# A graph layer whose adjacency streams through slots: five blocks kept beside the diagonal, 24 slots, products left in PSUM, part of the row sums on ScalarE

## The chip, the cores and the metric

The kernel runs on one core of a Trainium2 chip. The metric is the device time of one execution in microseconds; three runs of the kernel before gave 876.45, 876.23 and 874.97 us. The engines are TensorE (PE; PEld is its weight load), VectorE (DVE), ScalarE (ACT), GpSimd (POOL) and SyncE (SP), whose queue issues nearly all DMAs.

## The reference

What is computed, with N = 8192 nodes and 64 features:

```
h     = relu(layernorm(x))                      # (8192, 64)
A'    = adj + I;  d = rsqrt(A'.sum(axis=1))
A_hat = d[:, None] * A' * d[None, :]            # (8192, 8192)
out   = A_hat @ (h @ W + b)
out   = (out - mean0) * rsqrt(var0 + 1e-5) * gamma + beta   # over the nodes
x + leaky_relu(out, 0.01)
```

All is float32, and `adj` alone is 268 MB. Every row sum is needed before the columns can be scaled: `y[c]`, the scaled features of block c, needs `d` of block c, which needs the whole of row block c of `adj`.

## The kernel before, in words

`adj` is cut into 16 x 16 blocks (g, c) of 512 x 512, each laid out by the host in `adjt` as 128 partitions of 2048 numbers (1 MB, 8 KB a partition). The product of a block, 8 matmuls of 256 columns, adds y[c] times block (g, c) to row g. One SP queue loads the blocks one after another into 19 slots of SBUF; before each load SP waits until the slot's former block has been summed (`summed`) and used (`used`). Queue and engines work through the same list of steps, built by `make_schedule`.

Rows are taken from 0 to 15. In row g the order (`row_order`) is: the blocks left of the diagonal ("lower", c < g) mixed with the far ones (c > g + BAND), then the diagonal, then the BAND = 4 blocks right of it. DVE adds every block of a row into `racc` (two adds of 128 x 1024 a block, the first two blocks of a row in one pair), folds `racc` twice at the row's end into `rs`, and PE reduces `rs` over the partitions (four matmuls, the "degree"). ACT copies the degree, POOL takes the power -0.5 and scales y[g]. Then

- lower blocks have their product as they come, since y[c] of an earlier row is there;
- the diagonal and the BAND blocks right of it stay in their slots until y[c] of their column is ready ("held"), at most 15 blocks at once: 5 of the newest column and 10 of later ones;
- far blocks are summed and dropped, and loaded a second time at the end ("again", 66 blocks), when all y are ready.

In steps of a row, the degree of the row before stands at step `DEG_AT` = 2, and the held products of its column from step `DEFER_AT` = 4 on, one a step. A row has one 128 x 256 accumulator in a bank of PSUM of its own; ACT copies it out when the main chain ends (L381), and rows with "again" blocks use a bank a second time, which DVE adds at the end (L409). DVE then scales the row (L413) and takes its statistics (L415). Layer norm and `h @ W` run in eight chunks, one every four steps, in the first 32 steps; its stages stand between the adds in DVE's program.

Of the kernel before, what the change touches and what calls it, by code (L numbers as in the profile page):

```python
# [24 lines left out]

def row_order(g):


    lower, far = list(range(g)), list(range(g + BAND + 1, G))
    n = len(lower) + len(far)  # L30
    at = {-(-(i + 1) * n // g) - 1: c for i, c in enumerate(lower)}
    first = [at[t] if t in at else far.pop(0) for t in range(n)]
    return first + [g] + list(range(g + 1, min(g + BAND + 1, G)))


def make_schedule():

    steps, uses, chains = [], [], []
    held, main = {}, {}

    def new_chain(g, bank):
        chains.append(dict(g=g, bank=bank, uses=[]))
        return chains[-1]

    def add_use(step, ld, chain):
        u = dict(m=len(uses), load=ld, g=ld["g"], c=ld["c"], chain=chain, step=step["n"])
        uses.append(u)
        chain["uses"].append(u)
        ld["use"] = u
        step["uses"].append(u)  # L50

    def new_step(kind, g, c, t):
        ld = dict(g=g, c=c, kind=kind, n=len(steps), use=None, summed=None)
        steps.append(dict(n=len(steps), kind=kind, g=g, c=c, t=t, load=ld, uses=[], deg=None))
        return steps[-1]

    summed = 0
    for g in range(G):
        main[g] = new_chain(g, g % BANKS)
        deferred = [(r, g - 1) for r in range(g - 1, max(g - 2 - BAND, -1), -1)]  # L60
        for t, c in enumerate(row_order(g)):
            step = new_step("tile", g, c, t)
            ld = step["load"]
            if t >= 1:
                summed += 2
                ld["summed"] = summed
                if t == 1:
                    steps[-2]["load"]["summed"] = summed
            if t == DEG_AT and g >= 1:
                step["deg"] = g - 1  # L70
            if c < g:
                add_use(step, ld, main[g])
            elif c <= g + BAND:
                held[(g, c)] = ld
            if t >= DEFER_AT and deferred:
                rc = deferred.pop(0)
                add_use(step, held[rc], main[rc[0]])
        assert not deferred
    deferred = [(r, G - 1) for r in range(G - 1, G - 2 - BAND, -1)]
    rows = [2] + [g for g in range(G - 2 - BAND, -1, -1) if g != 2]  # L80
    again = [(g, c) for g in rows for c in range(g + BAND + 1, G)]
    again[XT_AT:XT_AT] = [None, None]
    last = {}
    for t, gc in enumerate(again):
        step = new_step("again" if gc else "xt", *(gc or (None, None)), t)
        if t == DEG_AT:
            step["deg"] = G - 1
        if gc:
            g = gc[0]
            if g not in last:  # L90
                last[g] = new_chain(g, (4 - len(last)) % BANKS)
            add_use(step, step["load"], last[g])
        if t >= DEFER_AT and deferred:
            rc = deferred.pop(0)
            add_use(step, held[rc], main[rc[0]])
    assert not deferred and len(uses) == G * G

    loads = [s["load"] for s in steps]
    free_from = {s: -1 for s in range(SLOTS)}
    free_from[SLOTS - 1] = 40  # L100
    occupant = {}
    busy_until = dict(free_from)
    xt = 0
    for ld in loads:
        s = min(busy_until, key=lambda q: (busy_until[q], q))
        assert busy_until[s] < ld["n"], (ld, busy_until)
        ld["slack"] = ld["n"] - busy_until[s]
# [3 lines left out]
        until = ld["n"]  # L111
        if ld["use"] is not None:
            until = max(until, ld["use"]["step"])
        if ld["kind"] == "xt":
            ld["half"] = xt
            xt += 1
            until = len(steps) + 1
        busy_until[s] = until

    chains.sort(key=lambda ch: ch["uses"][-1]["m"])  # L120
    finals = mains = 0
    for k, ch in enumerate(chains):
# [12 lines left out]
        ch["after"] = before[-1] if before else None
    assert finals == G
    return steps, uses, loads, chains


def layer_kernel(nc, x, xt, adjt, w, b, gamma, beta, consts, out):  # L140
# [9 lines left out]
    with ExitStack() as ctx:  # L150
# [54 lines left out]
        def tile(ld):  # L205
            return pool_t[:, ld["slot"]]
# [320 lines left out]
```

## Time and profile before

| | |
|---|---|
| runs, median (range) | 876.23 us (874.97 to 876.45) |
| the profiled execution, own time | 875.32 us |
| its span | 873.5 us |
| PE / DVE / ACT / POOL busy | 558.5 / 664.2 / 49.5 / 50.2 us |
| mean granted TensorE clock | 0.851 |
| moved by DMA | 344.87 MB, mean 395 GB/s |
| blocks loaded | 322 of `adjt`, 2 of `xt` (1 MB each), x 2 MB |

Busy times overlap. The page's slices are a fortieth of the span (21.8 us); a stretch is best read by the GB/s it moved beside the 421 GB/s of a stretch in which the queue never ran dry.

### The profile page before, as it was taken

Reading aid. Unit: us, or ns where it says so; the run is one execution under the profiler, and the core shown is the slowest. Engines: PE = TensorE matmul, PEld = TensorE weight load, DVE = VectorE, ACT = ScalarE, POOL = GpSimd, SP = SyncE. Lnnn points to the kernel's source line nnn. Section 1 sums busy time; section 2 is a strip of 40 time slices with the busy share of each in tenths; the row PEclk is TensorE's granted clock in tenths of the full one; section 3 lists DMA queues with packets and bytes.
Section 4 is the critical chain, followed back from the end, with each engine's and each line's share of the span. In section 5 each row is a group of like instructions: output and inputs, shape, how many; then the busy total and the mean of one; then the engine's idle time right before and its main releaser. Section 6 shows DMA issues by size and latency. Waiting matters only on the chain.

```text
span 873.5 us, 10950 instructions
## 1 busy us (share of the span) xinstructions
PE 558.5 (64%) x4416; PEld 356.3 (41%) x4416; DVE 664.2 (76%) x713; ACT 49.5 (6%) x121; POOL 50.2 (6%) x46
## 2 busy tenths in 40 slices
PE   0214441517382838375857767797989799997783
PEld 0213331304251515253534445454656456664441
DVE  3999999999989899998899899999999612101003
ACT  0101100000000000000000000000000023110002
POOL 0112110000100110000010100010001000000000
PEclk9999556658586969695969798988989989999997
DMA  8999949899999999999999999999999999999993
GB/s 332 421 421 423 420 162 424 354 424 371 398 391 397 412 392 420 395 420 364 410 386 423 377 422 392 421 421 421 420 421 422 419 420 421 420 421 421 420 422 152
DMA packets 50690, 344.87 MB, mean 395 GB/s; under 512 B 5969, under 2 KB 8145, under 8 KB 9169
## 3 DMA queue, kind: packets, MB, share of 16 engines
q1 hardware_dynamic: 49872, 343.95, 95.8%
q8 instruction: 35, 0.57, 0.3%
q10 hardware_dynamic: 768, 0.23, 0.1%
q14 instruction: 15, 0.11, 0.0%
HBM read 342.07 MB, written 2.10 MB: 394 GB/s over the span
## 4 chain that ended last, share of the span: by engine, by line
issue 84%; DVE 10%; POOL 4%; DMA 1%; ACTq 1%; POOLq 0%; ACT 0%; DVEq 0%
DVE racc L441 7%; POOL dinv L248 2%; POOL y L252 1%; DMA bet<-beta_dram 1%; DVE z L503 1%; DVE mean L459 1%; DVE var L468 1%; POOL rstd L244 0%; DVE y L479 0%; DVE tiles L473 0%; DVE tiles L431 0%; ACTq L342 0%; DVE mean L460 0%; DVE racc L446 0%; ACTq L338 0%
## 5 line engine op out<-in xcount | busy, mean ns | idle before, releaser
L275 PE MATMUL acc<-tiles,y 128*64 128x256 f32 x4096 | 502.7, 404 | 157.7 <-DMA tiles<-adjt_dram 152.6
L441 DVE TENSOR_TENSOR racc<-tiles,racc 128x1024 f32<-128x1024 f32 x448 | 526.2, 1230 | 29.9 <-DMA tiles<-adjt_dram 20.7
L275 PEld LDWEIGHTS acc<-tiles,y 128*64 128x64 f32 x4096 | 306.3, 145 | 337.0 <-DMA tiles<-adjt_dram 179.0
L409 DVE TENSOR_TENSOR z<-acc,z 128x256 f32<-128x256 f32 x11 | 4.7, 425 | 120.4 <-PE acc L275 120.4
L303 PE MATMUL m<-cst,tiles 128*128 128x128 f32 x32 | 8.9, 433 | 77.7 <-DVE tiles L474 77.7
L321 PE MATMUL dps<-cst,rs 128*128 128x1 f32 x128 | 22.0, 293 | 56.4 <-DVE rs L449 56.4
L248 POOL TENSOR_TENSOR dinv<-deg,power 128x4 f32<-128x4 f32 x16 | 22.9, 1430 | 548.5 <-ACT deg L370 548.5
L321 PEld LDWEIGHTS dps<-cst,rs 128*128 128x128 f32 x128 | 20.7, 245 | 64.6 <-DVE rs L449 58.9
L441 DVE TENSOR_TENSOR racc<-tiles 128x1024 f32<-128x1024 f32 x32 | 37.8, 1222 | 6.0 <-DMA tiles<-adjt_dram 5.4
L303 PEld LDWEIGHTS m<-cst,tiles 128*128 128x128 f32 x32 | 5.7, 216 | 80.6 <-DVE tiles L474 56.7
L413 DVE TENSOR_TENSOR z<-dps,z 128x256 f32<-128x256 f32 x16 | 6.8, 424 | 28.3 <-ACT z L381 27.9
L350 ACT ACTIVATE spread<-cst,dinv 128x128 f32<-128x128 f32 x64 | 20.4, 390 | 94.6 <-PE dps L285 93.5
L312 PE MATMUL m<-w,tiles 128*128 128x128 f32 x64 | 16.6, 441 | 9.6 <-ACT tiles L365 9.6
L370 ACT ACTIVATE deg<-dps 128x4 f32<-128x4 f32 x16 | 2.8, 172 | 345.7 <-PE dps L321 345.7
L446 DVE TENSOR_TENSOR racc<-racc 128x1024 f32<-128x1024 f32 x16 | 19.6, 1225 | 0.5
L381 ACT ACTIVATE z<-acc 128x256 f32<-128x256 f32 x16 | 6.2, 385 | 243.5 <-PE acc L275 243.5
L244 POOL TENSOR_TENSOR rstd<-var,power 128x8 f32<-128x8 f32 x8 | 14.0, 1745 | 97.6 <-DVE var L469 97.6
L312 PEld LDWEIGHTS m<-w,tiles 128*128 128x128 f32 x64 | 14.2, 327 | 12.8 <-ACT tiles L365 11.1
L459 DVE TENSOR_REDUCE mean<-z 128x8 f32<-128x512 f32 x8 | 5.4, 678 | 14.3 <-DMA bet<-beta_dram 14.3
L431 DVE TENSOR_TENSOR tiles<-tiles,cst 128x128 f32<-128x128 f32 x64 | 14.3, 285 | 1.6 <-DMA tiles<-adjt_dram 0.4
L252 POOL TENSOR_TENSOR y<-y,dinv 128x256 f32<-128x256 f32 x16 | 12.6, 787 | 1.3
L365 ACT ACTIVATE tiles<-m 128x512 f32<-128x512 f32 x8 | 8.8, 1095 | 58.9 <-PE m L303 58.9
(30 smaller groups left out, 94.6 us busy)
## 6 DMA issues: line engine op xcount, KB each, us to landing
tiles<-adjt_dram SPq DMA_DIRECT2D x322, 1024.0 KB, 16.0
z<-x_dram SPq DMA_DIRECT2D x1, 2048.0 KB, 10.5
tiles<-xt_dram SPq DMA_DIRECT2D x2, 1024.0 KB, 25.6
out_dram<-z SPq DMA_DIRECT2D x8, 256.0 KB, 2.1
cst<-consts_dram ACTq DMA_DIRECT2D x1, 160.0 KB, 4.3
w<-w_dram ACTq DMA_DIRECT2D x2, 16.0 KB, 6.1
bias<-b_dram ACTq DMA_DIRECT2D x1, 32.0 KB, 6.4
gam<-gamma_dram ACTq DMA_DIRECT2D x2, 0.2 KB, 7.4
```

Of the source, the lines that this page charges most:

```text
L244: nc.gpsimd.tensor_tensor(rstd[:], var[:], power[:], ALU.pow).then_inc(rstd_ready, 1)
L248: nc.gpsimd.tensor_tensor(dinv[:, g], deg[:, g], power[:, 0:RB], ALU.pow).then_inc(dinv_ready, 1)
L252: nc.gpsimd.tensor_tensor(rows, rows, dinv[:, g].unsqueeze(2).to_broadcast([P, RB, F]), ALU.mult).then_inc(y_ready, 1)
L275: mm = nc.tensor.matmul(bank[F * h:F * (h + 1), 0:HALF], y[:, RB * u["c"] + k, :], tile(ld)[:, k, HALF * h:HALF * (h + 1)], start=first an ...
L303: last = nc.tensor.transpose(m0[:, P * r:P * (r + 1)], xc[:, 2 * r:2 * r + 2, :].rearrange("p b f -> p (b f)"), ident)
L312: last = nc.tensor.matmul(m0[:, P * r:P * (r + 1)], h_t[:, P * r:P * (r + 1)], w2[:], start=True, stop=True)
L321: last = nc.tensor.matmul(dps[:, k:k + 1], rs[:, P * k:P * (k + 1)], ones[:, 0:1], start=True, stop=True)
L350: last = nc.scalar.activation(spread[:, P * k:P * (k + 1)], ident, ACT.Copy, scale=dinv[:, g, k:k + 1])
L431: last = nc.vector.tensor_tensor(at, at, ident, ALU.add)
L441: nc.vector.tensor_tensor(part, tile(ld)[:, 2 * a:2 * a + 2], other[:, 2 * a:2 * a + 2], ALU.add).then_inc(summed, 1)
L446: link(nc.vector.tensor_tensor(racc[:, 0:2], racc[:, 0:2], racc[:, 2:4], ALU.add))
L459: link(nc.vector.tensor_reduce(mean[:].unsqueeze(2), xs, AX.X, ALU.add))
```

## The change

- **Fewer loads.** BAND is 5 and there are 24 slots, so a row has 5 held blocks besides the diagonal and the second pass has 55 blocks in place of 66. At most 21 blocks are held. The room comes from `z`, `spread` and `rs`, which now lie in slots and in `racc`.
- **Far blocks on ScalarE.** What a row has right of its band comes straight from `adj`, row-wise, in pieces (`far_pieces`) of 128 x 2048, 1536, 2 x 1024 or 4 x 512 numbers: 67 DMAs for the 55 blocks. ACT sums each along its rows with `accum_out`; DVE no longer sees them.
- **The row's end.** DVE folds `racc` ahead of the row's last block and adds that block into `rs` in four adds of 128 x 512. The last block comes in two DMAs of 512 KB. Up to row 9 DVE itself adds degree and far sums to `deg`; from row 10 on ACT does it.
- **The diagonal's +1** is four more matmuls of 128 columns of y with the identity; DVE's four small adds are gone.
- **PSUM.** Two rows share a bank, seven banks, and nothing is evacuated between the passes but rows 0 and 1 (`zsave`).
- **Order by readiness.** `make_plan` estimates times with fixed costs and puts PE's products and degrees in the order in which they become ready; it also picks each load's slot, the one that it expects to be free first. The programs that come out are fixed.
- The spread of `d` for the final scaling is made on POOL, copied out of PSUM by ACT, and DVE multiplies from the accumulator.

The core of the diff (L numbers of the changed file in the rows below):

```
-BAND = 4
-SLOTS = 19
-BANKS = 6
+BAND = 5
+SLOTS = 24
+BANKS = 7
+RESTART_BANK = {0: 5, 1: 6}
...
+def far_pieces(g):
+    first, n = g + BAND + 1, G - 1 - BAND - g
+    if n <= 0:
+        return []
+    if n < RB:
+        parts = RB // n if n < 3 else 1
+        return [(k, parts, TS * first, TS * n, 0) for k in range(0, RB, parts)]
+    cuts = -(-n // RB)
+    widths = [n // cuts + (i < n % cuts) for i in range(cuts)]
+    return [(k, 1, TS * (first + sum(widths[:i])), TS * widths[i], i) for k in range(RB) for i in range(cuts)]
...
+    lower, far = list(range(g)), far_pieces(g)
+    lead, far = far[:2], far[2:]
...
+LOAD, TURN, ADD, FOLD, PIECE, PRODUCT, DEGREE, SCALE = 2.49, 2.0, 2.4, 2.0, 2.2, 1.97, 1.3, 3.0
...
+        degs = [u for u in waiting if u["kind"] == "deg" and u["ready"](start) is not None and u["ready"](start) <= start]
+        u = degs[0] if degs else best[2]
...
+        s = min(free_at, key=lambda q: (free_at[q], q))
+        ld["slot"], ld["before"] = s, occupant.get(s)
...
+                if ld["kind"] == "far":
+                    sp.dma_start(piece(ld), piece_of(adj, ld)).then_inc(slot_in[ld["slot"]], 16)
...
+                elif ld["split"] is not None:
+                    src = adjt[ld["g"], ld["c"]]
+                    sp.dma_start(tile(ld)[:, 0:2], src[:, 0:2]).then_inc(slot_in[ld["slot"]], 16)
+                    sp.dma_start(tile(ld)[:, 2:4], src[:, 2:4]).then_inc(split_in, 16)
...
+                    for r in range(parts):
+                        last = nc.scalar.activation(piece(ld)[:, r], piece(ld)[:, r], ACT.Copy,
+                                                    accum_out=farpart[:, g % 2, k + r, at:at + 1])
...
+                            if step["block"] == 2 and a == 1 and g >= 1:
+                                dve.wait_ge(deg_mm, g)
...
+                        if step["folds"]:
+                            dve.wait_ge(summed, sums)
+                            link(nc.vector.tensor_tensor(racc[:, 0:2], racc[:, 0:2], racc[:, 2:4], ALU.add))
+                            link(nc.vector.tensor_tensor(rs, racc[:, 0], racc[:, 1], ALU.add))
+                    if step["closes_row"]:
+                        for k in range(RB):
+                            if k == 2:
+                                wait_rest(dve, ld)
...
+                            nc.vector.tensor_tensor(rs, rs, tile(ld)[:, k], ALU.add).then_inc(summed, 1)
```

**Where the order moves: the end of row 9.** First VectorE, before. The rows are the last fold of row 9 and the first adds of row 10; `slot_inN` is the arrival of a block in slot N, and the first add waits for the row's first two blocks.

```order
L446 TENSOR_TENSOR racc<-racc 128x1024 [waits summed]
L449 TENSOR_TENSOR rs<-racc 128x512 [waits deg_mm,v_step]
L441 TENSOR_TENSOR racc<-tiles 128x1024 [waits summed,folded_rows,slot_in6,slot_in0]
L441 TENSOR_TENSOR racc<-tiles 128x1024 [waits folded_rows,summed]
L441 TENSOR_TENSOR racc<-tiles,racc 128x1024 [waits summed,slot_in5]
L441 TENSOR_TENSOR racc<-tiles,racc 128x1024 [waits summed]
L441 TENSOR_TENSOR racc<-tiles,racc 128x1024 [waits summed,slot_in2]
L441 TENSOR_TENSOR racc<-tiles,racc 128x1024 [waits summed]
L441 TENSOR_TENSOR racc<-tiles,racc 128x1024 [waits summed,slot_in0]
```

Slot 0 takes the row's first block and again its fifth: the loads turn in four slots. VectorE at the same place of the changed kernel, from the fold on:

```order
L619 TENSOR_TENSOR racc<-racc 128x1024 [waits summed]
L620 TENSOR_TENSOR racc<-racc 128x512 [waits v_step]
L627 TENSOR_TENSOR racc<-racc,tiles 128x512 [waits slot_in6,v_step]
L627 TENSOR_TENSOR racc<-racc,tiles 128x512 [waits summed]
L627 TENSOR_TENSOR racc<-racc,tiles 128x512 [waits summed,split_in]
L627 TENSOR_TENSOR racc<-racc,tiles 128x512 [waits summed]
L631 TENSOR_REDUCE farsum<-farpart 128x4 [waits far_done]
L636 SCALAR_TENSOR_TENSOR deg<-dps,farsum 128x4 [waits far_summed,deg_mm]
L614 TENSOR_TENSOR racc<-tiles 128x1024 [waits summed,slot_in5,slot_in21]
L614 TENSOR_TENSOR racc<-tiles 128x1024 [waits deg_mm,summed]
L614 TENSOR_TENSOR racc<-tiles,racc 128x1024 [waits summed,slot_in14]
```

The fold now stands ahead of the last block, and VectorE waits for the degree (`deg_mm`) before row 10's adds. Row 10's blocks lie in slots 21, 5 and 14, and its fourth, (10,3), goes into slot 21 again, its fifth into 5 and its sixth into 14: the loads turn in three slots.

TensorE at the same place, before: the product of (10,0), the degree of row 9, and what follows it.

```order
L275 MATMUL acc4<-tiles,y 64x256 [waits evac_main,y_ready,slot_in6]
L275 MATMUL acc4<-tiles,y 64x256 x7
L321 MATMUL dps<-cst,rs 128x1 [waits deg_ready,folded_rows]
L321 MATMUL dps<-cst,rs 128x1 x3
L275 MATMUL acc4<-tiles,y 64x256 [waits y_ready,slot_in5]
L275 MATMUL acc4<-tiles,y 64x256 x7
L275 MATMUL acc4<-tiles,y 64x256 [waits y_ready,slot_in2]
L275 MATMUL acc4<-tiles,y 64x256 x7
L275 MATMUL acc4<-tiles,y 64x256 [waits y_ready,slot_in0]
L275 MATMUL acc4<-tiles,y 64x256 x7
L275 MATMUL acc3<-tiles,y 64x256 [waits y_ready,diag_ready]
```

And TensorE in the changed kernel, there:

```order
L469 MATMUL acc5<-tiles,y 64x256 [waits y_ready,slot_in21]
L469 MATMUL acc5<-tiles,y 64x256 x7
L479 MATMUL dps<-cst,racc 128x1 [waits deg_ready,summed]
L479 MATMUL dps<-cst,racc 128x1 x3
L469 MATMUL acc5<-tiles,y 64x256 [waits y_ready,slot_in5]
L469 MATMUL acc5<-tiles,y 64x256 x7
L469 MATMUL acc5<-tiles,y 64x256 [waits y_ready,slot_in14]
L469 MATMUL acc5<-tiles,y 64x256 x7
L469 MATMUL acc2<-tiles,y 64x256 [waits y_ready,split_in,slot_in8]
L469 MATMUL acc2<-tiles,y 64x256 x7
```

The column's first held product follows two products after the degree in place of three, and all six of its column then run one after another, where before they were mixed with the new row's. The degree itself stands behind the product of (10,0). It does so after rows 9 to 14; up to row 8 it stands ahead of the new row's first product. Counted in the plan's list of loads, the first slots of a new row are used again three loads later after each of the rows 5 to 10, four later after rows 4 and 11, and six or more later elsewhere.

## Rows read from the trace of the kernel before

**Rows 1.** The page: span, TensorE's granted clock and DMA in 40 slices.

```profile
span 873.5 us, 10950 instructions
PEclk9999556658586969695969798988989989999997
DMA  8999949899999999999999999999999999999993
GB/s 332 421 421 423 420 162 424 354 424 371 398 391 397 412 392 420 395 420 364 410 386 423 377 422 392 421 421 421 420 421 422 419 420 421 420 421 421 420 422 152
```

**Rows 2.** The page: the two costliest groups (count | busy, mean ns | idle before).

```profile
L275 PE MATMUL acc<-tiles,y 128*64 128x256 f32 x4096 | 502.7, 404 | 157.7 <-DMA tiles<-adjt_dram 152.6
L441 DVE TENSOR_TENSOR racc<-tiles,racc 128x1024 f32<-128x1024 f32 x448 | 526.2, 1230 | 29.9 <-DMA tiles<-adjt_dram 20.7
```

**Rows 3.** Busy time by stretch (PE, PEld, DVE, ACT, POOL, clock, DMA share, GB/s).

```profile
0.00:20.00 20.00, 0.00 (x0) 0.00 (x0) 4.80 (x9) 1.91 (x2) 0.31 (x5) 1.00 0.87 324
100.00:140.00 40.00, 16.55 (x96) 12.45 (x96) 39.59 (x45) 2.99 (x4) 5.10 (x4) 0.65 0.69 281
160.00:600.00 440.00, 286.63 (x2296) 180.93 (x2298) 406.95 (x383) 5.37 (x20) 24.47 (x22) 0.81 0.98 400
600.00:840.00 240.00, 210.22 (x1778) 133.20 (x1774) 105.82 (x140) 23.07 (x74) 5.92 (x6) 0.96 1.01 421
```

**Rows 4.** What the SP queue waited for, 160 to 600 us (total, times, longest).

```profile
SPq L226 <- PE acc L275: 206.8, 114, 13.7
SPq L230 <- DVE racc L441: 180.7, 60, 17.3
```

**Rows 5.** What the SP queue waited for, 100 to 140 us.

```profile
SPq L230 <- DVE racc L441: 35.8, 8, 21.5
```

**Rows 6.** The block loads of line 230: issue to landing.

```profile
DMA to landing us min/median/max: 4.7/16.1/31.2
```

**Rows 7.** Timeline at the end of row 7 (start, duration, engine, operation, idle before).

```profile
359.18 1.23 DVE L446 TENSOR_TENSOR racc<-racc 128x1024 f32<-128x1024 f32 x1
360.44 0.69 DVE L449 TENSOR_TENSOR rs<-racc 128x512 f32<-128x512 f32 x1
...
361.69 3.33 PE L275 MATMUL acc<-tiles,y 128*64 128x256 f32 x16 [15.26 <-DMA tiles<-adjt_dram]
361.73 2.36 DVE L441 TENSOR_TENSOR racc<-tiles 128x1024 f32<-128x1024 f32 x2 [0.60 <-DMA tiles<-adjt_dram]
...
364.96 1.05 PE L321 MATMUL dps<-cst,rs 128*128 128x1 f32 x8
...
365.94 1.95 PE L275 MATMUL acc<-tiles,y 128*64 128x256 f32 x16
366.05 0.17 ACT L370 ACTIVATE deg<-dps 128x4 f32<-128x4 f32 x1 [22.64 <-PE dps L321]
366.30 1.08 POOL L248 TENSOR_TENSOR dinv<-deg,power 128x4 f32<-128x4 f32 x1 [39.11 <-ACT deg L370]
367.45 0.86 POOL L252 TENSOR_TENSOR y<-y,dinv 128x256 f32<-128x256 f32 x1
```

**Rows 8.** Groups of ScalarE (count | busy, mean ns | idle before).

```profile
L365 ACT ACTIVATE tiles<-m 128x512 f32<-128x512 f32 x8 | 8.8, 1095 | 58.9 <-PE m L303 58.9
L381 ACT ACTIVATE z<-acc 128x256 f32<-128x256 f32 x16 | 6.2, 385 | 243.5 <-PE acc L275 243.5
L359 ACT ACTIVATE tiles<-tiles 128x512 f32<-128x512 f32 x8 | 5.0, 630 | 28.6 <-DVE tiles L461 28.6
```

**Rows 9.** Stretches in which x comes in 1 KB runs, and PE idles.

```profile
4.00:6.00 2.00, 0.00 (x0) 0.00 (x0) 0.00 (x0) 0.00 (x0) 0.00 (x0) 1.00 1.07 372
140.00:160.00 20.00, 0.21 (x1) 0.21 (x2) 19.76 (x22) 0.00 (x0) 0.00 (x0) 0.50 1.01 421
```

**Rows 10.** Timeline of the end, last products on.

```profile
857.98 1.95 PE L275 MATMUL acc<-tiles,y 128*64 128x256 f32 x16
...
859.97 0.42 DVE L409 TENSOR_TENSOR z<-acc,z 128x256 f32<-128x256 f32 x1 [25.85 <-PE acc L275]
...
861.23 0.15 DVE L418 COPY stats<-m 128x6 f32<-128x6 f32 x1
```

More of the change, by code:

```diff
@@ L20 @@
 CB = N // P // CH
+X_SLOTS, SCRATCH_SLOT = (SLOTS - 3, SLOTS - 2), SLOTS - 1
 LN_EPS = 1e-5
@@ L30, in row_order @@
     n = len(lower) + len(far)
     at = {-(-(i + 1) * n // g) - 1: c for i, c in enumerate(lower)}
[L32 to L50, printed above, removed]
+    order = lead + [at[t] if t in at else far.pop(0) for t in range(n)]
@@ L52, in new_step, with make_steps @@
+    order += [g] + list(range(g + 1, min(g + BAND + 1, G)))
+    if g == G - 1:
+        order[-2:] = [g, g - 1]
+    return order
+def make_steps():
+    steps = []
     def new_step(kind, g, c, t):
[L53 to L54 removed]
+        ld = dict(n=len(steps), kind=kind, g=g, c=c, summed=None, far=None, product=None, split=None)
+        steps.append(dict(n=len(steps), kind=kind, g=g, c=c, t=t, load=ld, block=0, deg=None, closes_row=False))
@@ L55, in new_step @@
         return steps[-1]
-    summed = 0
+    adds = fars = 0
     for g in range(G):
[L59 to L69, printed above, removed]
-                step["deg"] = g - 1
[L71 to L78, printed above, removed]
@@ L82, in make_schedule @@
+    again = [(g, c) for g in AGAIN_ROWS for c in range(g + BAND + 1, G)]
     again[XT_AT:XT_AT] = [None, None]
-    last = {}
+    half = 0
     for t, gc in enumerate(again):
         step = new_step("again" if gc else "xt", *(gc or (None, None)), t)
-        if t == DEG_AT:
+        if gc is None:
+            step["load"]["half"] = half
+            half += 1
+        if t == 0:
             step["deg"] = G - 1
[L88 to L100, printed above, removed]
-    occupant = {}
[L102 to L107, printed above, removed]
+    return steps
+LOAD, TURN, ADD, FOLD, PIECE, PRODUCT, DEGREE, SCALE = 2.49, 2.0, 2.4, 2.0, 2.2, 1.97, 1.3, 3.0
@@ L136, in make_schedule @@
-    assert finals == G
-    return steps, uses, loads, chains
-def layer_kernel(nc, x, xt, adjt, w, b, gamma, beta, consts, out):
+        size = 1.0
+        if step["kind"] == "far":
+            size = ld["piece"][1] * ld["piece"][3] / (RB * TS)
+        begin = max(now["load"], free_at[s] + TURN)
+        now["load"] = begin + LOAD * size
+        ld["land"] = now["load"] + 0.3
+        while pe_step(ld["land"] - PRODUCT):
+            pass
+        free_at[s] = float("inf")
+        if step["kind"] == "far":
+            now["act"] = max(now["act"], ld["land"]) + PIECE * size
+            free_at[s] = now["act"]
+        elif step["kind"] == "tile":
+            if step["block"] > 1:
+                now["dve"] = max(now["dve"], ld["land"]) + ADD
+                if step["block"] == 2:
+                    step["with"]["sum_end"] = now["dve"]
+            ld["sum_end"] = now["dve"]
+            enqueue_product(ld, False)
+            if step.get("folds"):
+                now["dve"] += FOLD
+            if step["closes_row"]:
+                at = now["dve"]
+                u = dict(kind="deg", g=step["g"], seq=-1, ready=lambda _, at=at: at)
+                waiting.append(u)
+        elif step["kind"] == "again":
+            ld["sum_end"] = ld["land"]
+            enqueue_product(ld, True)
@@ L141, in layer_kernel @@
+def layer_kernel(nc, x, xt, adj, adjt, w, b, gamma, beta, consts, out):
     fp32 = mybir.dt.float32
     ACT, ALU, AX = mybir.ActivationFunctionType, mybir.AluOpType, mybir.AxisListType
-    steps, uses, loads, chains = make_schedule()
-    closes = {ch["uses"][-1]["m"]: ch for ch in chains}
-    by_final = {ch["final"]: ch for ch in chains if ch["final"] is not None}
+    steps = make_steps()
+    products, pe_order, z_slots = make_plan(steps)
+    chains, finals, pe_program = make_chains(products, pe_order)
+    loads = [s["load"] for s in steps]
+    row_sum = {s["g"]: s["load"]["summed"] for s in steps if s["closes_row"]}
+    row_end = {s["g"]: s["n"] for s in steps if s["closes_row"]}
+    assert all(o is None or o["product"]["m"] < finals[0]["end"] for _, o in z_slots)
+    first_main_end = chains[(0, False)]["end"]
```

497 lines of the change are left out of this document (322 added, 175 removed).

## The prediction

> **What bounds the kernel now.** I read the page's slices first [rows 1]. The reader is to see that the DMA line, not an engine, is full nearly everywhere: 421 GB/s in most slices, the whole of 600 to 840 us among them [rows 3]. So a block of 1.0486 MB costs 2.49 us wherever the queue never runs dry, and the kernel is a stream of bytes with holes in it. The groups of costly instructions come second: DVE's adds (526.2 us, 1230 ns each, two a block) [rows 2] cost 2.46 us a block, as much as the load. Third, the stretches, to size the holes [rows 3]: 0 to 20 us moved 324 GB/s, a hole of (421-324)/421 x 20 = 4.6 us (nothing is loaded yet); 100 to 140 us moved 281, a hole of 13.3 us; 160 to 600 us moved 400, a hole of 21.9 us; after 600 us none. Fourth, who makes them: at 100 to 140 us SP waits for DVE alone [rows 5], which is busy 39.59 of 40 us [rows 3] (layer norm between the adds); at 160 to 600 us it waits for products and adds about equally [rows 4], because the held blocks fill the slots at each row's end until y of the row is there. What follows the last product is a chain of small steps [rows 10].
>
> **The change part by part.**
>
> *Eleven loads fewer* (322 to 311 blocks' worth; the second pass loads 55 in place of 66): 11 x 2.49 = 27.4 us. They are gone from a stream that is never dry there, so nothing gives this back.
>
> *The hole at 100 to 140 us.* Rows 0 to 2 have 27 far blocks, and DVE is rid of 27 x 2.46 = 66 us of adds in them [rows 2]. ScalarE gets them. Its price for 2048 numbers isn't in the trace: from 630 ns for 512 numbers in SBUF and 385 for 256 [rows 8] the slope is 0.96 ns, so 630 + 1536 x 0.96 = 2.1 us; four times the 512 row is 2.5 us; as slow as the strided copy (1095 ns for 512) it would be 4.4. I take 2.1 to 2.5, since a plain contiguous copy is nearest to the 630 row. That is 57 to 68 us, plus 8 x (0.63 + 1.10) = 14 us of layer norm, inside some 120 us of loading, and 21 slots absorb a lag of several blocks. I put the hole at nothing: 13.3 us gained, and 0 as the other end. Beside it, the Trainium skill (ScalarE: Activation LUTs, What ACT_TABLE_LOAD costs) has 186 ns + 0.833 ns a number without pointer operands, which for 512 gives 613 ns, where the row has 630, and for 2048 1.9 us; the sum would stay as it is.
>
> *The holes at row ends.* All 21.9 us of before go, and new ones come. Before, a row's end ran so: fold 1.23 and 0.69 us, a first product of the new row on a cold PE 3.33, the degree 1.05, ACT 0.17, POOL 1.08 and 0.86 [rows 7], with four slots to turn in (19 less 15 held). Now there are three (24 less 21), but the fold is out of the way. Let T be the landing of a row's last block, and 4.7 us the least time from issue to landing [rows 6], so a load that is to land on the beat must be issued 4.7 us before. y is ready at about T + 1.4 (two adds of 0.69) + 1.05 + 0.2 + 1.08 + 0.86 = T + 4.6, and the first held block is free by T + 8.0 with a cold product of 3.33. The first load that needs one of its slots is the seventh or so and must be issued near T + 12.8. So the column is in time, with 4.8 us to spare; this wait of before is gone.
>
> What is late next is the turn of the three slots. A row's first block is released only when it has been added together with the second, a pair of 2.36 us [rows 7], and the load three later goes into its slot:
> - after rows 7 and 8: (8,0) lands at T + 7.5, (8,1) at T + 10.0, both are added at T + 12.4 with 0.1 for the semaphore; the load into the slot of (8,0) should land at T + 15.0 and be issued at T + 10.3. Late by 2.2 us, twice;
> - after row 6 the pieces ahead are three quarters long (1.87 us to load), which leaves 0.3 less: 2.5 us;
> - after row 9: (10,0) lands at T + 2.5 and its product stands ahead of the degree. PE has been idle, so 3.33 and then 1.05 [rows 7] end at T + 6.9; DVE waits for it with both halves behind, and ends at T + 9.5 where T + 5.3 was wanted: 4.2 us;
> - after row 10 only the second half waits: T + 8.1 for T + 5.3, 2.8 us; after row 11, with four slots, 0.4;
> - after row 5 the leading far pieces turn in 2.5 + 2.1 to 2.5 us where 5.3 is wanted: nothing, but with only 0.3 us of cover, and 3 x the excess if ScalarE is slower.
>
> Sum 14.3 us: (21.9 - 14.3) = 7.6 gained. Ends: none of it (a shorter issue to landing than the least one seen), or as much again.
>
> *Behind SP's wait* on such a slot stand all later loads, also those whose slot is free; that is why each lateness counts in full. DVE's wait for the degree keeps back the new row's adds, priced above. The diagonal's four matmuls cost PE under 1 us a row (a product's 8 of 256 columns take 1.95 [rows 7]), in slack: PE's 16 to 21 products in rows 10 to 15 are 31 to 41 us of the 39.8 us of a row, and the stretch that follows has 0.5 us of slack a load. DVE in rows 10 to 15 has 14 x 2.36 + 1.22 + 1.23 + 5 x 0.69 = 39 us of 39.8.
>
> *Smaller runs in the stream.* x came in runs of 1 KB at 372 GB/s [rows 9], 12% under 421. If the loss goes with one over the run's length, 6 KB costs 0.6%, 4 KB 1.7%, 2 KB 5% against 8 KB; 30 blocks of the first kind, 20 of the second and 1 of the last are 0.6 block: 1.5 us lost. That `adj` is read with a stride of 32 KB has no row; lower end 0, upper end below among the rivals.
>
> *The tail* loses the add L409 (0.42) and a copy with its gap (0.15 and more) [rows 10]: 0.7 us.
>
> **Sum**: 27.4 + 13.3 + 7.6 + 0.7 - 1.5 = 47.5 us. The profiled execution took 875.3 us itself (span 873.5), so 827.8; the median of the runs shown is 0.9 above it: 829 us.
>
> **The rivals.**
> *The row ends cost more* (0.19). PE's products now come as they are ready, in short bursts between waits, and at half clock one takes 3.33 us, more than a load; a stretch with hardly any product has a granted clock of 0.50, 1.2 GHz [rows 9]. If each of the six row ends and the rows between lose as much again, 14.3 us more: 843 us. Against: PE's total is well under the stream's. The Trainium skill (TensorE: Matmul & The Clock Gate, HAM oscillation) warns of just this; the trace agrees as to the clock.
> *The start stays dry* (0.09). Each of eight layer norm chunks now goes to and fro between DVE and a ScalarE that stands in line for far pieces; were a chunk to take over 13 us, y[1] would come after 120 us and the slots be full as before: 829 + 13.3 = 842 us.
> *No holes at all* (0.12). If the three slots turn in time, 14.3 us less: 814 to 815 us.
> *Not faster* (0.04). The row-wise reads from `adj` jump 32 KB from run to run and come as 67 smaller DMAs, and 16 blocks in halves. 55 blocks carry it; the gain of 47.5 us is gone once each costs 0.86 us more, a rate of 313 GB/s; at 1 us more each it is 829 + 55 = 884 us. Against: 1 KB runs still had 372. Another rule makes the same sign: the fixed part of a DMA, 4.7 - 2.49 = 2.2 us, counted for each of the 28 additional DMAs in full is 62 us, 891 us; but before, loads land every 2.49 us though each takes at least 4.7, so it overlaps. The Trainium skill (DMA: Bandwidth & Descriptors, Measured) asks for DMAs of 1 MiB or more, which speaks against pieces; here no run shows it yet.
>
> **How the numbers follow.** The forecast (0.56) is 829 with its own range 820 to 838. Both ends of 8 in 10 reach into the neighbours: 814 for no holes, 846 for row ends at twice the price and something of the start. A difference under 0.2% (1.8 us) can't be told from none. Faster 0.96, within 0.2% 0.01, slower 0.03: all cases but the last lie far below 874.
>
> **What would show it.** Right: GB/s of 421 from 10 us to about 320 us; dips of 2 to 4 us after the ends of rows 6 to 10, in which SP waits for DVE (`summed`), the longest after row 9; the second pass at 2.49 us a load; ScalarE's piece of 2048 at 2.1 to 2.5 us. Wrong: a dip before 150 us; waits of SP for products (`used`) of more than 10 us in all; a mean rate under 415 GB/s in stretches without waits (small runs, stride); a piece over 2.8 us, by which the rows up to 6 would stall as well.

## The result and the profile after

The changed kernel takes 845.59 us (median of 4 runs, 845.00 to 846.00), the kernel before 875.60 (4 runs). The ratio is 0.966, with a 95% interval of 0.964 to 0.968. That is 30.0 us faster; 47.5 were forecast. The time lies outside the 820 to 838 us that the prediction gave its own forecast, and 0.4 us inside its outer end of 846, beside the rival "the row ends cost more" (843 us). The profiled execution took 845.0 us itself.

The page of the kernel after: its span, TensorE's clock and DMA in 40 slices of 21.1 us.

```profile
span 843.2 us, 11154 instructions
...
PEclk9998665758686869696969597988998999999998
DMA  8999999999999989898979899999999999999994
GB/s 330 421 417 420 419 421 420 418 420 418 386 416 381 414 332 418 346 420 324 417 309 422 342 373 421 376 413 422 420 420 419 420 419 421 421 421 421 421 420 157
DMA packets 53777, 333.35 MB, mean 395 GB/s; under 512 B 6240, under 2 KB 8416, under 8 KB 20192
```

Before, the deepest dip was the sixth slice (162 GB/s) [rows 1]; it is gone, and nothing runs dry until the eleventh slice, 211 us. From there to 550 us every second slice or so dips, once for each row end (a row takes 39.8 us, nearly two slices). The bytes are 11.5 MB fewer, the eleven blocks.

The page's costliest groups after (count | busy, mean ns of one | idle before).

```profile
L469 PE MATMUL acc<-tiles,y 128*64 128x256 f32 x4096 | 497.5, 402 | 80.0 <-DMA tiles<-adjt_dram 64.3
...
L614 DVE TENSOR_TENSOR racc<-tiles,racc 128x1024 f32<-128x1024 f32 x306 | 361.7, 1228 | 59.2 <-DMA tiles<-adjt_dram 48.8
```

VectorE's group has 165 us less than in [rows 2]. What ends most of the idle time ahead of both groups is a block that arrives: it is still the stream that counts.

Busy time by stretch (PE, PEld, DVE, ACT, POOL, clock, DMA share, GB/s), to be read against [rows 3].

```profile
100.00:140.00 40.00, 12.84 (x88) 10.46 (x88) 30.41 (x35) 16.22 (x18) 2.22 (x3) 0.65 1.01 420
160.00:600.00 440.00, 289.60 (x2388) 218.74 (x2386) 338.16 (x319) 45.81 (x68) 20.49 (x20) 0.79 0.96 390
600.00:800.00 200.00, 187.10 (x1628) 131.53 (x1624) 97.42 (x120) 6.17 (x17) 23.46 (x22) 0.97 1.01 420
```

100 to 140 us is full. 160 to 600 us moved 390 GB/s where it moved 400 before: a hole of (421-390)/421 x 440 = 32.4 us, against 21.9. I call this number "the holes" below; every kernel is measured by it.

The two timelines that matter follow. The first is the end of row 7, whose last block lands at T = 341.0 us (start, duration, engine, operation, idle before).

```profile
340.82 1.22 DVE L619 TENSOR_TENSOR racc<-racc 128x1024 f32<-128x1024 f32 x1
342.08 0.69 DVE L620 TENSOR_TENSOR racc<-racc 128x512 f32<-128x512 f32 x1
342.81 2.94 DVE L627 TENSOR_TENSOR racc<-racc,tiles 128x512 f32<-128x512 f32 x4
...
345.80 1.86 PE L479 MATMUL dps<-cst,racc 128*128 128x1 f32 x8 [15.52 <-DVE racc L627]
...
347.94 1.01 POOL L422 TENSOR_TENSOR dinv<-deg,power 128x4 f32<-128x4 f32 x1 [42.84 <-DVE deg L636]
...
348.57 13.69 PE L469 MATMUL acc<-tiles,y 128*64 128x256 f32 x100 [0.91 <-DMA tiles<-adjt_dram]
349.03 0.61 POOL L426 TENSOR_TENSOR y<-y,dinv 128x256 f32<-128x256 f32 x1
351.09 2.36 DVE L614 TENSOR_TENSOR racc<-tiles 128x1024 f32<-128x1024 f32 x2 [3.23 <-DMA tiles<-adjt_dram]
353.50 2.36 DVE L614 TENSOR_TENSOR racc<-tiles,racc 128x1024 f32<-128x1024 f32 x2
358.91 2.36 DVE L614 TENSOR_TENSOR racc<-tiles,racc 128x1024 f32<-128x1024 f32 x2 [3.04 <-DMA tiles<-adjt_dram]
361.84 4.81 DVE L614 TENSOR_TENSOR racc<-tiles,racc 128x1024 f32<-128x1024 f32 x4 [0.57 <-DMA tiles<-adjt_dram]
```

The row sum is ready at 345.75 = T + 4.8, and y at 349.6 = T + 8.7. The pair of adds of (8,0) and (8,1) ends at 353.45, and the load of (8,3) into the slot of (8,0) is issued at 353.5. The next, (8,4), goes into the slot of the held block (2,7), whose product stands right behind that of (8,0) on TensorE: it is issued at 355.0, when that product ends, and each one after it 1.7 to 1.8 us later, a product apart. The second timeline is the end of row 10, T = 475.5.

```profile
477.40 2.94 DVE L627 TENSOR_TENSOR racc<-racc,tiles 128x512 f32<-128x512 f32 x4
...
478.05 3.68 PE L469 MATMUL acc<-tiles,y 128*64 128x256 f32 x16 [14.58 <-DMA tiles<-adjt_dram]
...
480.56 1.22 DVE L614 TENSOR_TENSOR racc<-tiles 128x1024 f32<-128x1024 f32 x1 [0.22 <-DMA tiles<-adjt_dram]
...
481.67 1.87 PE L479 MATMUL dps<-cst,racc 128*128 128x1 f32 x8
...
483.64 1.23 DVE L614 TENSOR_TENSOR racc<-tiles 128x1024 f32<-128x1024 f32 x1 [1.85 <-PE dps L479]
...
484.89 7.91 SPq L404 DMA_DIRECT2D tiles<-adjt_dram  x5
```

A cold product, a cold degree, then the second half of an add; SP could issue nothing for 21 us before 484.9. The stretches of 2 us around it say the same in bytes (columns as above).

```profile
480.00:482.00 2.00, 2.00 (x12) 0.86 (x8) 1.56 (x2) 0.00 (x0) 0.00 (x0) 0.50 0.55 229
482.00:484.00 2.00, 2.00 (x12) 1.79 (x13) 0.36 (x1) 0.26 (x1) 0.09 (x1) 0.50 0.02 8
484.00:486.00 2.00, 2.00 (x12) 1.12 (x10) 2.00 (x3) 0.00 (x0) 1.92 (x2) 0.50 0.22 33
486.00:488.00 2.00, 2.00 (x16) 1.23 (x14) 1.55 (x2) 0.00 (x0) 0.47 (x1) 0.71 0.70 279
```

For the row ends one by one I took the landings of the last blocks of successive rows, less the 39.8 us that 16 blocks take. Lost after rows 4 to 11: 1.8, 2.7, 4.8, 4.7, 4.5, 6.0, 6.6 and 2.4, together 33.5 us; after row 0 1.4, after row 14 1.1, after the others 0.3 or less.

### The profile page after: what moved, and what is told of

Its sections match the earlier page's. It is cut to its first block, busy times and chain, and to the rows that moved or that the text cites. A ratio compares the mean times of both kernels' runs of the same rounds, so it can differ in the third digit from the quotient of the medians.

```text
span 843.2 us, 11154 instructions
## 1 busy us (share of the span) xinstructions
PE 562.1 (67%) x4548; PEld 409.1 (49%) x4548; DVE 531.7 (63%) x580; ACT 138.6 (16%) x192; POOL 62.7 (7%) x62
## 2 busy tenths in 40 slices
DMA packets 53777, 333.35 MB, mean 395 GB/s; under 512 B 6240, under 2 KB 8416, under 8 KB 20192
## 4 chain that ended last, share of the span: by engine, by line
PE 33%; issue 28%; DMA 28%; DVE 5%; POOL 3%; ACT 2%; ACTq 1%; SPq 0%; POOLq 0%; DVEq 0%
PE acc L469 29%; DMA tiles<-adjt_dram 25%; DMA tiles<-adj_dram 2%; POOL rstd L418 2%; DVE racc L614 1%; PE dps L479 1%; DMA bet<-beta_dram 1%; ACT tiles L571 1%; PE acc L502 1%; POOL dinv L422 1%; DVE racc L627 1%; DVE tiles L704 1%; PE dps L487 1%; ACT tiles L562 1%; PE acc L466 1%
## 5 line engine op out<-in xcount | busy, mean ns | idle before, releaser
L469 PEld LDWEIGHTS acc<-tiles,y 128*64 128x64 f32 x4096 | 348.7, 145 | 206.9 <-DMA tiles<-adjt_dram 78.3
L614 DVE TENSOR_TENSOR racc<-tiles,racc 128x1024 f32<-128x1024 f32 x306 | 361.7, 1228 | 59.2 <-DMA tiles<-adjt_dram 48.8
L571 ACT ACTIVATE tiles<-tiles 128x1536 f32<-128x1536 f32 (+3 forms) x72 | 108.0, 1502 | 219.8 <-DMA tiles<-adj_dram 219.8
L479 PE MATMUL dps<-cst,racc 128*128 128x1 f32 x128 | 26.6, 329 | 131.1 <-DVE racc L627 131.1
L479 PEld LDWEIGHTS dps<-cst,racc 128*128 128x128 f32 x128 | 25.3, 294 | 139.9 <-DVE racc L627 136.9
L627 DVE TENSOR_TENSOR racc<-racc,tiles 128x512 f32<-128x512 f32 x64 | 44.3, 692 | 3.3
L502 PE MATMUL acc<-cst,tiles 128*128 128x128 f32 x32 | 8.0, 398 | 44.3 <-DVE tiles L662 44.2
L432 POOL TENSOR_TENSOR racc<-cst,dinv 128x512 f32<-128x512 f32 x16 | 16.6, 1039 | 72.7 <-PE dps L487 72.7
L511 PE MATMUL acc<-w,tiles 128*128 128x128 f32 x64 | 14.7, 402 | 9.5 <-ACT tiles L562 9.5
L619 DVE TENSOR_TENSOR racc<-racc 128x1024 f32<-128x1024 f32 x16 | 19.6, 1225 | 0.5
L511 PEld LDWEIGHTS acc<-w,tiles 128*128 128x128 f32 x64 | 12.6, 293 | 12.3 <-ACT tiles L562 10.7
## 6 DMA issues: line engine op xcount, KB each, us to landing
tiles<-x_dram SPq DMA_DIRECT2D x1, 2048.0 KB, 10.5
tiles<-adj_dram SPq DMA_DIRECT2D x4, 512.0 KB, 13.4
```

Of the source, the lines that this page charges most:

```text
L432: nc.gpsimd.tensor_tensor(spread[f % 2].rearrange("p (k i) -> p k i", i=P), ident.unsqueeze(1).to_broadcast([P, RB, P]), dinv[:, ch["g"]]. ...
L469: mm = nc.tensor.matmul(row[F * h:F * (h + 1), :], y[:, RB * u["c"] + k, :], tile(ld)[:, k, HALF * h:HALF * (h + 1)], start=opens and k == ...
L479: mm = nc.tensor.matmul(dps[:, k:k + 1], rs[:, P * k:P * (k + 1)], ones[:, 0:1], start=True, stop=True)
L502: mm = nc.tensor.transpose(m0[:, P * r:P * (r + 1)], xc[:, 2 * r:2 * r + 2, :].rearrange("p b f -> p (b f)"), ident)
L511: mm = nc.tensor.matmul(m0[:, P * r:P * (r + 1)], h_t[:, P * r:P * (r + 1)], w2[:], start=True, stop=True)
L571: last = nc.scalar.activation(piece(ld)[:, r], piece(ld)[:, r], ACT.Copy, accum_out=farpart[:, g % 2, k + r, at:at + 1])
```

## The experiments

Each was compared with the kernel before on its own chip (875.85 to 877.28 us there). "Holes" is worked out as above from 160 to 600 us. "Spare" is the number of slots less the blocks held at a row's end; where it says nothing else, it is the least of all row ends. `make_plan` runs anew for each kernel: where slots or bands differ, it picks other slots and moves some products at the row ends, in e4_slots23 and e3_band4 above all. In e1_one_less TensorE's order at the ends of rows 5 to 9 is that of the changed kernel, and the first slots of a row are used again four loads later in place of three.

| kernel | median us (range) | ratio to before, 95% | holes us | spare |
|---|---|---|---|---|
| the changed kernel | 845.59 (845.00 to 846.00) | 0.964 to 0.968 | 32.4 | 3 |
| e4_slots23 | 869.34 (867.25 to 870.81) | 0.988 to 0.995 | 54.3 | 2 |
| e1_one_less | 833.94 (832.10 to 834.81) | 0.946 to 0.955 | 19.9 | 4 after rows 5 to 10 |
| e2_two_less | 828.64 (826.41 to 829.32) | 0.942 to 0.949 | 10.5 | 5 after 5 to 9, 4 after 4, 10 |
| e8_three_less | 826.53 (826.15 to 827.29) | 0.941 to 0.947 | 5.2 | as e2, one more from row 10 on |
| e3_band4 | 843.23 (843.12 to 844.00) | 0.958 to 0.965 | 2.1 | 9 |
| e5_fold_last | 846.45 (845.01 to 847.90) | 0.961 to 0.969 | 34.5 | 3 |
| e9_no_fold | 844.21 (841.59 to 845.39) | 0.960 to 0.964 | 32.4 | 3 |
| e6_pe_busy | 841.49 (840.08 to 845.19) | 0.958 to 0.965 | 27.2 | 3 |
| e7_copy_first | 848.64 (845.18 to 849.14) | 0.965 to 0.971 | 36.6 | 3 |
| e11_copy_busy | 841.65 (840.63 to 844.98) | 0.958 to 0.963 | 28.2 | 3 |
| e10_best | 823.67 (823.42 to 824.95) | 0.938 to 0.941 | 3.1 | as e8 |

**e1_one_less: row 5 keeps four blocks beside the diagonal, not five.**

```
-BAND = 5
+BANDS = [5, 5, 5, 5, 5, 4, 5, 5, 5, 5, 5, 5, 5, 5, 5, 5]
...
-    first, n = g + BAND + 1, G - 1 - BAND - g
+    first, n = g + BANDS[g] + 1, G - 1 - BANDS[g] - g
```

Every other use of BAND changes likewise. Block (5,10) isn't held from row 5 to row 10, which leaves a slot more at six row ends, and is loaded twice: 2.49 us.

> Row 5 keeps four blocks beside the diagonal instead of five: (5,10) is loaded twice, so one more slot turns freely after rows 5 to 10. Theory A (the stream stops because the leading loads of a row wait for slots released three loads earlier): each of the six rows 6 to 11, which lost 2.8, 4.8, 4.6, 4.5, 5.9 and 6.7 us, loses 2.5 less, one load more is paid: 845.6 + 2.5 - 15 = 833 us. Rival B (the stops come from y of the row being late, so that held blocks are freed late): a free slot more also moves that need 2.5 us later, about the same 833, but the late loads would be those behind waits for held products. Rival C (the DMA itself is slower: row-wise reads, smaller runs, halves): nothing gained, 848.

833.94 us, 11.7 less than the changed kernel with a load more. The holes fell by 12.5 us. Its stretch of 160 to 600 us:

```profile
160.00:600.00 440.00, 302.36 (x2452) 227.43 (x2450) 346.76 (x329) 48.00 (x69) 21.75 (x21) 0.80 0.98 402
```

**e4_slots23: one slot fewer** (`SLOTS = 23`), and the plan that follows from it. The opposite dose.

> One slot fewer, the bands as they are: two slots turn freely at a row's end. Theory A: 2.5 us more for each row end after rows 4 to 11, some 20 us: 866 us. If y of the row is the bound and the turn of slots is not: each row end waits for the column's first product anyway, under 8 us more, 850 to 853. Rival C: no change.

869.34 us, 23.8 more, and the holes 21.9 us larger:

```profile
160.00:600.00 440.00, 268.49 (x2196) 205.73 (x2194) 315.33 (x301) 45.93 (x68) 19.72 (x20) 0.78 0.91 369
```

**e3_band4: four blocks in every row, as before, with all the rest of the change** (`BANDS` all 4, row 10 added to the rows of the second pass). It has the eleven loads again, more row-wise pieces than the changed kernel, and nine spare slots.

> Four blocks kept in every row with the 24 slots: 66 blocks in the second pass, 9 slots turn freely. Theory A: 11 loads more, 27.4 us, and all 33.9 us of stops in rows 5 to 12 gone: 839 us, no dip in GB/s between 20 us and the end. Rival C (the DMA is slower by itself): 27.4 more and little back, 865 to 873.

843.23 us. The holes are all but gone:

```profile
160.00:600.00 440.00, 308.91 (x2490) 232.79 (x2492) 347.13 (x332) 60.04 (x84) 22.16 (x22) 0.80 1.02 419
```

Two things follow. The pieces, their stride of 32 KB, the split blocks, the new order and the work on ScalarE cost the stream under 1%: with all of them it moves 419 GB/s. And the fifth block, as the change has it, is worth 2.4 us less than nothing: 27.4 us of loads saved, 30.3 us of holes made (32.4 - 2.1). What made the changed kernel faster than before is the rest of it; no run here takes that apart, the five slots more from the work moved to ScalarE for one.

**e2_two_less and e8_three_less: rows 4 and 5 keep four; then rows 4, 5 and 10.** For e8, `BANDS[10] = 4` as well, and (10,15) is loaded again first in the second pass.

> Rows 4 and 5 keep four blocks beside the diagonal: two slots more turn freely after rows 5 to 9, one after rows 4 and 10, for two loads more than the changed kernel. Theory A (turn of slots): of what the version with one block less still loses in rows 5 to 10 (0.6, 1.1, 2.2, 2.1, 2.2, 4.8 us), up to 2.5 us a row go, 10.7 us, for 2.5 us of load: 826 us. If what is left there is the restart of the DMA or a cold TensorE and not slots, nothing goes: 836 us.

> Rows 4, 5 and 10 keep four blocks: as before, and a slot more after rows 10 and 11 too, where the version with one block less loses 3.6 and 3.1 us. Theory A: 5 us less of stops and 2.5 us more of load than with two blocks less, 823.5 us. Rival: the last rows wait for products of a saturated TensorE, nothing comes back, 828.5 us.

828.64 and 826.53 us. The blocks given up, one after another, cost 2.49 us each and took 12.5, 9.4 and 5.3 us of holes away: a fourth or fifth spare slot pays, and the gain shrinks each time.

**e5_fold_last: the fold goes back behind the row's last block**, which is added with two adds of 128 x 1024 as before the change.

```
-                step["folds"] = nth == blocks - 1
+                step["folds"] = nth == blocks
...
-                    if step["block"] >= 2 and not step["closes_row"]:
+                    if step["block"] >= 2:
```

> The fold is put back behind the row's last block (two adds of 128 x 1024, then the two folds), all else as changed. By the prediction's step (row sum ready 1.4 us after the last landing) the degree would now come 3 us later after each row, and rows 9 to 11, which wait for it, would lose 3 us more each: 855 us. Theory A with DVE saturated (the five blocks before the last arrive every 2.49 us and take 2.46, so the fold ahead of the last block only delays its adds; the trace has the row sum 4.9 us after the landing in either order): no change, 844 to 848 us.

846.45 us, within 1 us of the changed kernel. **e9_no_fold** goes further and leaves out the fold's two adds (L619 and L620), so that the row sum holds a part of the row only.

> The changed kernel without the two folds of a row (the row sum then holds a part of the row only): VectorE reaches the last block 1.96 us earlier, so the row sum and the degree come some 2 us earlier. If the lateness of the row sum (4.9 us after the last landing, where the prediction had 1.4) is on the path at the ends of rows 9 to 11, these lose 2 us less each: 839 us. If the turn of slots by the first blocks is all: 845 us.

844.21 us, 1.4 less, and the same holes of 32.4 us; the ranges of the runs overlap. With or without 1.9 us of fold, the row ends cost the same.

**e6_pe_busy: TensorE is kept at work while it waits.** Ahead of the first product or degree at the ends of rows 4 to 11 stand 26 matmuls of the identity whose result nothing reads.

```
             for kind, u in pe_program:
+                g = {"deg": lambda: u["g"], "product": lambda: u["g"] - 1 if u["c"] == 0 else -1}.get(kind, lambda: -1)()
+                if 4 <= g <= 11 and g not in kept:
+                    kept.add(g)
+                    pe.wait_ge(deg_ready, g)
+                    for _ in range(KEEP):
+                        nc.tensor.matmul(dps[:, HALF:TS], ident, cst[:, 0:HALF], start=True, stop=True)
```

> The changed kernel with 26 matmuls of 256 columns without use (identity with constants, into a part of PSUM that nobody reads) put on TensorE ahead of the first product or degree at the ends of rows 4 to 11, so that it comes there at full clock. If the cold clock is a part of the row ends (after row 10 a product of 3.68 us, a degree of 1.87 and a second product of 3.7 stand in the line, against 1.95, 1.05 and 1.75): rows 10 to 12 lose about 3 us less each, the others up to 0.8: 833 to 838 us. If only the turn of slots through VectorE counts: 845 us as before.

841.49 us, 4.1 less. The timeline at the end of row 10, which answers to the second one above:

```profile
462.24 11.49 PE L525 MATMUL dps<-cst 128*128 128x256 f32 x52
...
476.87 1.95 PE L470 MATMUL acc<-tiles,y 128*64 128x256 f32 x16 [3.14 <-DMA tiles<-adjt_dram]
...
479.19 1.05 PE L480 MATMUL dps<-cst,racc 128*128 128x1 f32 x8 [0.38 <-DVE racc L635]
```

The product falls from 3.68 to 1.95 us and the degree from 1.87 to 1.05. The losses after rows 9, 10 and 11, where the product stands ahead of the degree or DVE waits for it, fell from 15.0 to 9.9 us; those after the other rows stayed. The 4.1 us alone are near the noise, since one of the four runs took 845.19 us; e11_copy_busy (841.65) and e10_best below, 2.9 us under e8 with no overlap of the runs, point the same way.

**e7_copy_first: in rows 7 to 9 ScalarE copies the first block into the accumulator**, so that its slot needn't wait for the second block and the pair of adds.

```
+                if step["block"] == 1 and step["g"] in COPY_ROWS:
...
+                    nc.scalar.activation(racc[:], tile(step["load"]), ACT.Copy).then_inc(first_copied, 1)
...
+                    if before["copied"] is not None:
+                        sp.wait_ge(first_copied, before["copied"])
```

> In rows 7, 8 and 9 ScalarE copies the row's first block into the sum, so its slot is free 2.1 us after its landing and no longer waits for the second block's landing and pair of adds (2.5 + 2.4 us); VectorE adds the second block onto it. Slots and order are as in the changed kernel. Theory A: the first late load of each of these rows is on time but for the next one's, 2 to 2.5 us a row back of the 4.8, 4.6 and 4.5 lost: 838.5 us. If the coupling of the first two blocks is not the wait: 845 us.

848.64 us: missed. The copy and the product of (8,0), which the slot needs as well, with the first add after them:

```profile
350.68 1.91 ACT L588 ACTIVATE racc<-tiles 128x2048 f32<-128x2048 f32 x1 [0.28 <-DMA tiles<-adjt_dram]
350.70 9.67 PE L478 MATMUL acc<-tiles,y 128*64 128x256 f32 x66 [0.93 <-DMA tiles<-adjt_dram]
...
353.46 4.83 DVE L632 TENSOR_TENSOR racc<-tiles,racc 128x1024 f32<-128x1024 f32 x4 [3.48 <-DMA tiles<-adjt_dram]
```

The copy ends at 352.6, but TensorE is at half clock, and the slot's load is issued at 354.5, when the product is done: 3.8 us after the landing instead of 5.0. And the load behind it waits for the second product, of the held (2,7), as it did without the copy: it is issued 6.1 us after the first landing (350.7), against 6.5 (348.5 to 355.0). The wait for DVE had two waits for PE right behind it. In rows 7 to 9 the losses came to 11.8 us for 13.9; the next three rows lost 17.9 for 15.0. **e11_copy_busy** puts both together, e7 with e6's matmuls.

> The copy of the first block by ScalarE in rows 7 to 9 together with the kept-busy TensorE. The copy alone gained nothing, and its trace has the load into the slot of (8,0) issued when the cold product of (8,0) ended, 3.7 us after its landing. With the product at 1.95 us the slot is free 2.0 to 2.2 us after the landing: rows 7, 8 and 9 lose 2 to 2.5 us less each than with TensorE busy alone (841.5): 834.5 us. If the copy gains nothing here either, the coupling of the first two blocks was never the wait: 841 us.

841.65 us, that is e6's time; missed again. In the rows with the copy the losses are smaller than in e6 (9.5 for 13.4 us), and in the next three larger by as much (13.3 for 9.9). The plan of loads and slots is the same in both. Why these rows give it back isn't settled.

**e10_best: e8 and e6 together.**

> Rows 4, 5 and 10 with four blocks and TensorE kept busy at the ends of rows 4 to 11. The stops left with three blocks less are 8.3 us in all, of which 3.2 in rows 10 to 12; the busy TensorE takes back up to 2 us: 824.5 us. No change if with five slots to turn in the cold clock is hidden: 826.5 us.

823.67 us (5 runs), the fastest version: 6.1% less time than before and 2.6% less than the changed kernel. The page:

```profile
GB/s 326 421 417 418 421 422 418 420 420 419 418 420 420 419 419 417 413 418 418 417 416 419 403 414 422 419 420 419 422 420 418 419 420 420 421 420 421 420 418 152
```

## Why the prediction was right in part, and where it failed

**What held.** The eleven loads: 333.35 MB is 11 blocks fewer, from a stream at 420 to 421 GB/s; 27.4 us. The hole at 100 to 140 us: gone, 13.3 us, and with it the rival of a dry start. ScalarE's piece of 2048 numbers takes 1.91 us and 0.19 more for the sum, together the 2.1 of the lower end. The formula of the Trainium skill (ScalarE: Activation LUTs, What ACT_TABLE_LOAD costs) gave an estimate of 1.9 us for it, and this trace agrees (count | busy, mean ns | idle before):

```profile
L571 ACT ACTIVATE tiles<-tiles 128x2048 f32<-128x2048 f32 x20 | 38.1, 1908 | 61.2 <-DMA tiles<-adj_dram 61.1
L571 ACT ACTIVATION_READ_ACCUMULATOR tiles<-tiles 128x1 f32 x72 | 13.5, 188 | 0.0
```

Smaller runs: 419 GB/s for 422 from 20 to 100 us, and 420 for 421 later; of the order of the 1.5 us that the sum has, though that was counted wrongly: `far_pieces` gives 20 of the 55 blocks in runs of 8 KB and only 4 in runs of 4 KB, by which the prediction's own rule has 0.3 block, or 0.8 us. The tail: from the end of the last product to the end of the span 13.0 us for 13.6 [rows 10], so 0.6 for 0.7.

**What failed is one term**, "the holes at row ends": 14.3 us forecast, 7.6 gained on before; 32.4 measured, 10.5 lost. Those 18.1 us are the whole difference between 827.8 and 845.0, but for a microsecond. By its own steps:

- *"The row sum at T + 1.4, y at T + 4.6."* Measured T + 4.8 and T + 8.7 after row 7. The five blocks ahead of the last come every 2.49 us and each costs DVE 2.46, so DVE has no time for the fold before the last block is there: the fold starts at 340.8, as the last block lands. "The fold is out of the way" was wrong. But it is not what cost the time: putting the fold back (e5) or leaving it out (e9) moved the time by 1 us or so.
- *"The first held block is free by T + 8.0, 4.8 us to spare."* Measured T + 14.0 (355.0), where T + 12.8 was wanted. The held product waits on TensorE behind that of (8,0), which lands at T + 7.6 and is cold, and is half cold itself: 6.5 us for the two. The wait "of before" was not gone; it ends 1.5 us behind that for the adds, and e7, which repairs the adds alone, ran into it.
- *"What is late next is the turn of the three slots."* The right cause, shown by dose: with 2, 3, 4 and 9 spare slots the holes are 54.3, 32.4, 19.9 and 2.1 us with nearly the same instructions around them. Only its size was off. After row 7 the pair of adds ended at T + 12.5, where T + 12.4 was said, and the load was issued 2.2 us late, as was said; but it took 5.4 us to land and not 4.7, and landed 2.9 us off the beat. Later landings were off the beat by another 0.4 and 1.1 us, and the row lost 4.7 us at a place priced at 2.2.
- *"A cold product of 3.33, then 1.05."* After row 10 the product started at T + 2.5, as said, but they took 3.68 and 1.87: DVE's second half ended at T + 9.3 for T + 8.1. Two cold instructions stand behind each other there, and I had only the first cold. e6, which warms both, gains 4.1 us by the medians, of the 18. It is the mechanism of the rival "the row ends cost more". Of TensorE at half clock the Trainium skill (TensorE: Matmul & The Clock Gate, HAM oscillation) warns; the trace agrees, the clock being 0.50 from 476 to 486 us.
- *"After row 5 nothing, after row 11 0.4."* 2.7 and 2.4 measured, and 1.8 after row 4, of which nothing was said. The cover of 0.3 us that the prediction named was no cover.
- *"4.7 us the least time from issue to landing."* Taken as the price of every restart; after the stream had run dry it was 4.8 to 5.4, and the three loads behind it took 5.5 to 10.5. After row 8 the first late load, (9,2) into the slot of a far piece, was issued at T + 5.3, in time by the 4.7 us; it took 6.9 and landed 2.1 us off the beat.

So each stop was priced as a single lateness with all else on the beat. What the eight row ends lost, beside their prices and the part that lies in one late landing soon after the restart (its load was issued 7 us or more before it):

| after row | priced us | lost us | of it, the late landing |
|---|---|---|---|
| 4 | 0 | 1.8 | |
| 5 | 0 | 2.7 | 1.4 |
| 6 | 2.5 | 4.8 | 1.0 |
| 7 | 2.2 | 4.7 | 1.1 |
| 8 | 2.2 | 4.5 | 1.3 |
| 9 | 4.2 | 6.0 | 1.4 |
| 10 | 2.8 | 6.6 | 1.8 |
| 11 | 0.4 | 2.4 | 1.5 |

At six of these seven landings, all but the one after row 8, the trace has a packet of 16 KB on queue q8. The page's line of that queue (packets, MB, share of 16 engines):

```profile
q8 instruction: 36, 0.59, 0.3%
```

The packet starts between 0.2 us before and 1.6 us after the landing before, and takes 1.0 to 1.2 us; the load lands 1.0 to 1.8 us late. In the twelve traces of the changed kernel and the experiments, 65 such landings between 160 and 600 us came 0.9 us or more off the beat, and 53 of them have such a packet, one that starts between the landing before and theirs or up to 0.6 us ahead; of the 1924 that were not so late, 186 have one. So the loading of instructions fits 8 of the 18 us; no run takes it away, so that it is the cause is not shown.

The rival had the time right (843) by doubling the term. Its reason, half clock, was shown for some 4 of the 18 us (e6; in rows 7 to 9 its matmuls did not keep the first product warm, so that share was not measured). That the measured time lies inside the outer range is luck to that extent: the forecast's mechanism gave 829. How the other 14 divide between releases that come later, the longer landing and the restart is read from the traces, not shown by a run.

**The other rivals.** "No holes at all" falls with the dips. "Not faster" falls with e3: 419 GB/s with even more pieces. The Trainium skill (DMA: Bandwidth & Descriptors, Measured) asks for 1 MiB or more a DMA; here pieces of 768 KB and halves of 512 KB, back to back on one queue, cost under 1%.

**The signs that were named.** SP waited for products for 235.9 us in 160 to 600, where more than 10 was to mean that the prediction is wrong. That sign was badly chosen: e3 waits 136.7 us for products and is never dry. A queue that has loads in flight waits for nothing that is lost. Of the signs for "right", the full stream to about 320 us failed too, since the dips begin at 211 us, at the end of row 4, and the longest stop came after row 10 and not row 9; the second pass at 420 GB/s and the piece at 2.1 us came as said.

The chain of waits of SP, 160 to 600 us, after (total, times, longest):

```profile
SPq L392 <- PE acc L469: 235.9, 132, 17.9
SPq L404 <- ACT tiles L571: 104.1, 17, 16.7
SPq L404 <- DVE racc L614: 20.4, 23, 3.5
```

and in e3_band4:

```profile
SPq L392 <- PE acc L469: 136.7, 87, 7.9
SPq L404 <- DVE racc L614: 117.8, 70, 8.4
```

Only the longest wait tells these two apart, 17.9 against 8.4 us. It is no fixed limit: e10_best has waits up to 14.4 us and holes of 3.1.

**What stays open.** Whether the instruction packets cause the landings that come 3.4 to 4.3 us after the one before, soon after a restart: they stand beside most of them, and no run moves or removes them. And why rows 10 to 12 of e7 and e11 lose more than those of the kernels without the copy.

## What to carry to other kernels

Where a stream turns through slots and some of them hold data for later, count the slots that are free to turn at the worst moment, and weigh a held block against the loads that it saves: here it saved 2.49 us and, as the last one held, cost 12.5. Try one slot more and one fewer first; it takes one number, and the slope tells what all repair of waits around it can be worth. When you price a stop of a stream by hand, price the restart too: the first late load takes longer than the least one seen, and those behind it are late as well.

## What the runs showed of the hardware

- ScalarE's sum along a row costs an instruction of its own: `ACTIVATION_READ_ACCUMULATOR`, 0.19 us after each of 72, 13.5 us in all.
- A stream that ran dry needed 4.8 to 5.4 us from issue to first landing of 1 MB, and moved 66 to 92% of its rate in stretches that begin 1.1 to 4.5 us after that issue (279 GB/s at 486 to 488 us; 389 and 369 at 356 to 360; for 421).
- 16 KB packets of instructions on queue q8, 36 in the changed kernel, took 0.9 to 1.2 us each. Soon after a restart the load beside which one ran landed 1.0 to 1.8 us late at six row ends; in e3_band4, whose stream never ran dry from 160 to 600 us, one of 20 such loads was 0.9 us late or more.
- With TensorE at 0.50 of its clock (1.2 GHz) eight matmuls of the degree took 1.87 us, at 1.00 (2.4 GHz) 1.05. The matmuls of e6 kept the clock up at the end of row 10, where the wait after them was 3.1 us; in e11, after a wait of 4.1 us at the end of row 7, the degree took 1.48 and the product behind it was at 0.50 again.
